# Two pieces of GpSimd work leave the expert layer's block of a two-layer decoder: a memset to the first stage, a weight split to behind the mixer's time steps

**Profile.** The page is one execution under the profiler, slowest core; times in us unless marked ns, Lnnn a source line. Parts: engine busy times, 40 slices in busy tenths (PEclk is TensorE's granted clock), DMA queues, the critical chain, the costliest instruction groups (busy, mean ns, idle before and its releaser), DMA issues. The chain is left out here.

```text
span 1343.6 us, 20256 instructions
## 1 busy us (share of the span) xinstructions
PE 1191.8 (89%) x6224; PEld 900.0 (67%) x6224; DVE 840.6 (63%) x1465; ACT 688.5 (51%) x1450; POOL 783.5 (58%) x638
## 2 busy tenths in 40 slices
PE   7898785879999999999946999999999999999834
PEld 4676343657777777777735777777777777777623
DVE  2466464666866877778566646464646465656586
ACT  0476121455537347265314857575757575757432
POOL 1690047537769678694137848484858585756150
PEclk9699897899999999999977999999999999999956
DMA  9100000212222112120006001010101010200010
GB/s 355 54 2 2 1 1 0 78 31 64 71 70 70 62 55 86 62 70 31 31 18 214 19 32 48 24 54 23 55 19 59 16 62 16 62 0 31 0 36 31
DMA packets 29335, 67.79 MB, mean 50 GB/s; under 512 B 4656, under 2 KB 6384, under 8 KB 26736
## 3 DMA queue, kind: packets, MB, share of 16 engines
q1 hardware_dynamic: 27856, 64.51, 14.8%
q10 hardware_dynamic: 1440, 2.79, 0.6%
HBM read 66.04 MB, written 1.25 MB: 50 GB/s over the span
## 5 line engine op out<-in xcount | busy, mean ns | idle before, releaser
L76 PE MATMUL ps<-xT_hi,mx_win_hi 128*128 128x512 f32 x320 | 136.8, 428 | 4.7 <-DVE mx_xc L1159 4.7
L1159 DVE SCALAR_TENSOR_TENSOR mx_xc<-ps,mx_convw,mx_xc 128x510 f32<-128x510 f32 x144 | 107.1, 745 | 35.6 <-ACT mx_xc L1065 22.9
L77 PE MATMUL ps<-xT_rest,mx_win_hi 128*128 128x512 f32 x320 | 127.1, 397 | 0.0
L78 PE MATMUL ps<-xT_hi,mx_win_rest 128*128 128x512 f32 x320 | 127.1, 397 | 0.0
L1647 DVE CUSTOM_DVE_ANT_0 xa_neg<-ps,xa_nmask 128x512 f32<-128x512 f32 x128 | 88.3, 690 | 58.9 <-PE ps L78 56.4
L91 POOL TENSOR_TENSOR mx_win_hi<-mx_win,zero 128x512 fp32r<-128x512 f32 x80 | 91.3, 1142 | 57.5 <-DMA mx_win<-in_win 57.4
L93 POOL TENSOR_TENSOR mx_win_rest<-mx_win,mx_win_hi 128x512 fp32r<-128x512 f32 x80 | 117.0, 1463 | 6.3
L1563 ACT ACTIVATE xa_prob<-xa_neg,xa_nmax 128x512 f32<-128x512 f32 x128 | 92.6, 723 | 53.1 <-DVE xa_nmax L1647 52.7
L1630 DVE TENSOR_TENSOR xa_neg_rest<-xa_neg,xa_sq_hi 128x512 fp32r<-128x512 f32 x48 | 51.1, 1065 | 82.6 <-ACT xa_sq_hi L1548 82.6
L1660 DVE TENSOR_TENSOR xa_probT_rest<-ps,xa_probT_hi 128x512 fp32r<-128x512 f32 x128 | 87.5, 684 | 15.4 <-ACT xa_probT_hi L1573 14.9
L91 POOL TENSOR_TENSOR mx_wout_hi<-mx_wout,zero 128x512 fp32r<-128x512 f32 x32 | 40.6, 1268 | 84.4 <-DMA mx_wout<-in_wout 84.4
(11 more groups left out here) (287 smaller groups left out, 3443.7 us busy)
## 6 DMA issues: line engine op xcount, KB each, us to landing
mx_win<-in_win SPq DMA_DIRECT2D x80, 256.0 KB, 2.6
xa_win<-in_xwin SPq DMA_DIRECT2D x48, 256.0 KB, 2.6
mx_wout<-in_wout SPq DMA_DIRECT2D x8, 1024.0 KB, 4.8
xa_wout<-in_xwout SPq DMA_DIRECT2D x8, 1024.0 KB, 4.7
ctx<-in_ctx SPq DMA_DIRECT2D x1, 2048.0 KB, 13.9
xa_ctxT<-in_ctxT SPq DMA_DIRECT2D x2, 1024.0 KB, 8.2
wqkv<-in_wqkv ACTq DMA_DIRECT2D x4, 384.0 KB, 7.4
xT<-in_xT SPq DMA_DIRECT2D x4, 256.0 KB, 7.4
```

The source lines that it names most:

```text
L76: pe.matmul(out, a_hi, b_hi, start=start and n == 0, stop=False)
L77: pe.matmul(out, a_hi, b_lo, start=False, stop=False)
L78: last = pe.matmul(out, a_lo, b_hi, start=False, stop=stop and n == len(terms) - 1)
L1159: dve.scalar_tensor_tensor(out=acc[:, :, n:], in0=src[:, :, 0:S - n], scalar=s.convw[:, bass.ds(g, 1), j, KC - 1 - n], in1=acc[:, :, n:], ...
```

**Timings so far.**

| what | value |
|---|---|
| time, median of 3 | 1343.78 us (1340.38 to 1344.49) |
| the profiled execution's own time | 1345.4 us |
| its span | 1343.6 us |
| TensorE busy | 1191.8 us (89%) |
| VectorE, ScalarE, GpSimd busy | 840.6, 688.5, 783.5 us |
| memset of `cum_rows`, in the expert block at 187.01 us | 5.21 us |
| GpSimd idle before its first work of the second block (at 43.70 us) | 37.28 us |
| the expert block's first instruction, the mixer's first instruction | 186.93, 228.06 us |

**Reference program.**

```python
x = _layernorm(x + attn0(x)); x = _layernorm(x + fake_quant(x) @ fake_quant(ctx))
x = _layernorm(x + x @ W_base.T + b_base + lora_of_top2_experts(x))      # the expert layer
x = _layernorm(x + mixer(x))
...
# mixer: 64 heads of 64, 8 groups, convolution of 4 taps, state of 128
proj = einsum('bld,pd->blp', x, in_proj_w)          # gate, x/B/C, dt
xBC = silu(causal_conv(hbc))                        # 4 taps
dt_p = softplus(dt + dt_bias); dA = exp(dt_p * -exp(A_log))
state = state * dA_t + dtx_t * B_t;  y_t = state . C_t      # scan over 256 tokens
yn = (yg * rsqrt(mean(yg*yg) + EPS)) * norm_weight * silu(gate)
out = einsum('bli,di->bld', yn, out_proj_w)
```

**Change tried.** The memset of rows 0 to 63 of `cum_rows` goes from the head of GpSimd's work in the expert layer's block to the end of its work in the first block (`attention_qkv`). The split of group 0's output weight goes from the end of GpSimd's work in the expert layer's block into the mixer, ahead of its first turn and behind a wait for the last of VectorE's time steps (`parted` at 5). The operations and their sizes stay the same.

```diff
--- before.py
+++ after.py
@@ -216,7 +216,7 @@
                 sp.wait_ge(stored, 16 * TT)
 
 
-def attention_qkv(nc, m, ps, a, loads_sync, loads_scalar):
+def attention_qkv(nc, m, ps, a, s, loads_sync, loads_scalar):
 
     with ExitStack() as c:
         sem = lambda s: c.enter_context(nc.semaphore(f"qkv_{s}"))
@@ -307,6 +307,7 @@
             pool.memset(a.v[:], 0.0).then_inc(v_zero, 1)
             pool.wait_ge(v_zero, 1)
             pool.memset(a.v[:, :, :, HD0:HD0 + 1], 1.0).then_inc(v_zero, 1)
+            pool.memset(s.cum_rows[0:64], 0.0).then_inc(s.zeroed, 1)
 
 
 def attention_heads(nc, m, ps, a):
@@ -564,7 +565,7 @@
             a.v = sba("att_v", [P, TT, NKV0, 32])
             a.o = sba("att_o", [P, TT, D])
             a.oT = sba("att_oT_all", [P, KD, T])
-            attention_qkv(nc, m, ps, a, loads_sync, loads_scalar)
+            attention_qkv(nc, m, ps, a, s, loads_sync, loads_scalar)
             attention_heads(nc, m, ps, a)
             attention_turn_out(nc, m, ps, a)
 
@@ -713,15 +714,12 @@
 
 
 def start_mixer_splits(pool, m, s):
-    pool.memset(s.cum_rows[0:64], 0.0).then_inc(s.zeroed, 1)
     pool.wait_ge(m.ld_dt, 80)
     split(pool, m, s.wdt[:].rearrange("p k n -> p (k n)"), s.wdt_hi[:].rearrange("p k n -> p (k n)"),
           s.wdt_rest[:].rearrange("p k n -> p (k n)"), s.wdt_cut, s.wdt_split, 0)
     for j in range(NT1):
         pool.wait_ge(s.ld_win[j], 16)
         split_tile(pool, m, s, 0, j)
-    pool.wait_ge(s.ld_wout, 16)
-    split_wout(pool, m, s, 0)
 
 
 def place_mixer_tables(act, m, s):
@@ -1043,6 +1041,9 @@
                     pool.wait_ge(s.ld_wout, 16 * (g + 1))
                     split_wout(pool, m, s, g)
 
+            pool.wait_ge(d.parted, 5)
+            pool.wait_ge(s.ld_wout, 16)
+            split_wout(pool, m, s, 0)
             turn(0, True, False)
             with pool.Fori(1, G1 - 1) as g:
                 turn(g, False, False)
```

**Forecast.** The prediction took GpSimd to bound the kernel where the change acts, in the expert layer's block. Its sum was 1343.8 - 5.5 (block end) - 6 (mixer) = 1332 us, range 1326 to 1339.

**Outcome.** The kernel now needs 0.5% less time.

The changed kernel takes 1335.97 us (median of 9 runs, 1333.17 to 1338.3) against 1340.83 us for the kernel before (9 runs, 1339.38 to 1344.99). The two medians differ by 4.9 us, a quotient of 0.9964. The ratio that comes with an interval is 0.995 (95% from 0.9935 to 0.9966), and by it the kernel takes 6.7 us less; so the gain is 5 to 7 us.

A forecast was written before the change was run, and what follows sets the result against it.

The forecast's parts named there:

- GpSimd bounded the expert block, and VectorE would take over: Expert layer's block: GpSimd's last split ends it at 226.94 us; without moved work GpSimd ends near 212, VectorE sets the end.
- The forecast for the block: Expert layer's block: its end comes 4.4 + 5.2 - 4 = about 5.5 us earlier.
- VectorE's end moves both ways: Expert layer's block: normalisations and small operations end VectorE about 5 us earlier; earlier splits slow sums and routing, 4 us.
- its 5.21 us among the work that leaves the block: Expert layer's block: memset and four output weight splits leave, GpSimd ends about 15 us earlier; memset falls into first-stage idle time.
- The parting steps stand free in the mixer: 3.6 us: Mixer: GpSimd's splits no longer run beside VectorE's four steps of parting, about 3.6 us less.
- the mixer's first group was to give 6 us: Mixer: 3.6 us from the parting steps and another 2.4 us from TensorE's clock, together 6 us.
- a clock that TensorE keeps: Mixer's first taps: with a wait of about 1 us, not 4.70, TensorE may keep its clock, another 2.4 us.
- The way to the other side, a backlog of GpSimd that reaches group 1: Mixer: group 1's first tiles come 10 us late, early contention cancels the block's gain; about 1348 us, chance of slower 0.02.

**Why the prediction was right, and its sum too large.**

**The main cause.** The time fell by 0.5% (6.7 us by the ratio, 4.9 by the medians) because the split of the first output weight left the expert layer's block, whose end GpSimd had set, and because GpSimd now waits for VectorE's time steps before it splits anything in the mixer. With the split's move and its wait alone the kernel took 0.9946 of the time before, with the memset moved too 0.995, with the memset's move alone 0.9988. In the traces 5.15 us come from the expert block (from its first instruction to the mixer's first 35.97 us, not 41.12) and 2.4 us from the mixer's first group (67.10 us from the mixer's first instruction to group 1's first taps, not 69.47); 0.6 us of these 7.5 is lost again before the layer norm behind the mixer, which comes 515.4 us behind the expert block's start before and 508.5 after. The prediction said 1332 us, 11.8 less than the 1343.8 it started from; measured were 1335.97 us, inside its range of 1326 to 1339. As a saving, that range was 5 to 18 us, and the measured 5 to 7 us stand at its small end. Part of the closeness of 1332 and 1336 is luck: nine runs of the kernel before have a median 3 us under the three that the prediction started from.

**GpSimd bounded the expert block, and VectorE would take over.** Right. Before, GpSimd ended at 226.94 us and VectorE at 222.55; after, GpSimd ends at 212.35 and VectorE at 220.59, and the mixer starts 1.07 us behind VectorE. The forecast for the block was 5.5 us, the traces show 5.15.

**VectorE's end moves both ways: 5.2 us gained at the layer norm, 4 us lost at the routing.** Right, with sizes of 4.5 us (from the last sum into `ln_z`, which opens the layer norm, to VectorE's end 13.64 us before, 9.12 after) and 3.8 us (from the block's start to that sum 21.97 us before, 25.78 after). The four normalisations fell from 5.23 to 1.92 us, since GpSimd had finished. Only 2.3 of these 3.3 us reached VectorE's end, because its last steps (`xT_rest`) then waited for ScalarE's `xT_hi`; the small steps ahead of them gave 2.2 us. The residual sums rose from 2.92 to 4.29 us, the routing's end came 2.4 us later, and TensorE, after a wait of 2.20 us, ran its next four products in 3.23 us instead of 1.93. So of the 3.8 us some 2.4 are waiting on GpSimd and 1.3 are TensorE's clock. That clock loss is no fixed cost: two other kernels with the same work in this block (the changed one without the split's wait, and the one with the taps ahead of the tokens' time steps) had their slow stretch at its head, beside VectorE's sums, and took 34.70 us for the block, not 35.97. The block was 6.4 us shorter there than before, so it is partly chance that 5.15 us came so close to 5.5. The memset did not slow the residual sums (2.91 us beside it) and a split did (4.29). By the Trainium skill, page "SBUF — State Buffer", section "Who interferes with whom", a VectorE instruction with two SBUF inputs contends with a GpSimd instruction that reads SBUF and not with one that only writes it; the trace agrees. The same section counts casts and `tensor_scalar` with the operations that can contend, under conditions on their operands; the trace agrees there too, with a cast of 1.40 us beside a split and 0.42 without, and with the normalisations.

**The memset.** The prediction counted its 5.21 us among the work that leaves the block, and gave it no price of its own. The runs give it next to none: with the memset moved alone the ratio is 0.9988, with an interval that ends at 1, and on top of the split's move it gives nothing that can be measured (0.9946 without it, 0.995 with it). This memset is work that VectorE did not feel. Taking it away from the head of the block let the splits, which VectorE did feel, start 5 us earlier, beside the routing. So the memset's 5.21 us left GpSimd's share of the block, and nearly nothing of it was saved.

**The parting steps stand free in the mixer: 3.6 us.** Right: the steps that part the sums took 2.76 us, not 6.16, so 3.4 us. With both moves but without the wait for the last step they took 6.81 us, and the kernel took 0.9997 of the time before (0.9979 to 1.0014). So the wait is worth most of the gain: 6.3 us by the ratios, 4.6 by the medians. Before the change and without the wait it was the splits of group 1's tiles that met these steps, so what the wait does here is to hold these back. The wait alone, with the output weight's split left in the expert block, was not run; so how far the two add up is not shown.

**The step that failed: the mixer's first group was to give 6 us, and gave 2.4.** The prediction let the parting's 3.6 us pass on in full and added 2.4 us for a clock that TensorE keeps. Three things took most of the rest.
- A wait that had been hidden. VectorE also needs ScalarE's `dt_tok` before its first taps. Before, it was ready 2 us ahead of the slow parting's end; now VectorE waits 1.48 us for it, so the taps start only 1.5 us earlier in the mixer and not 3.6. With that wait moved behind the taps, TensorE's wait fell from 2.92 to 0.92 us, and from `dt_raw` (the first step on the dt products) to the score product (`mx_xc` by `mx_xc`) it took 35.57 us and not 37.16.
- The products of the time steps ended 0.3 us later, counted from the mixer's start.
- The clock gave and took. TensorE did keep its clock behind the shorter wait: the next tile came 3.9 us earlier, 2.4 of it by the clock, as forecast. The prediction had tied this to a wait of about 1 us, and it came at 2.92 us, so that part is in some measure luck. But the score products ran at half clock in the trace after, and at full clock in the trace before, behind the same wait of 3.74 us (0.9 us), and the last 32 products of `mx_decay` by `mx_dtx` in that group took 5.13 us and not 4.50 (0.6 us). That took back 1.5 us. It is not shown that the change did this: with the memset moved alone, the mixer's code is that of before, and there too the clock was 0.50 at this place. In five of the six traces it was 0.50 to 0.58 there; the one at 1.00 is that of the kernel before.

Rows of two stretches of TensorE each, the products behind the wait for the first taps and the score products; columns are the stretch, its length, busy time and count, granted clock, DMA share and GB/s. First the kernel before, then the changed one:

```profile
core 0: us, PE busy (x), PEclk, DMA share, GB/s
246.00:252.00 6.00, 5.77 (x15) 0.54 0.29 71
273.80:276.30 2.50, 1.97 (x12) 1.00 0.00 0
```

```profile
core 0: us, PE busy (x), PEclk, DMA share, GB/s
238.00:244.00 6.00, 5.68 (x24) 1.00 0.45 103
263.50:266.30 2.80, 2.74 (x9) 0.55 0.00 0
```

The clock is at 0.54 and 1.00 before, and at 1.00 and 0.55 after.

**The way to the other side, a backlog of GpSimd that reaches group 1.** It did not come. The split costs GpSimd 9.5 us (234.55 to 244.04), it then works through the waiting tiles without a gap, and still waits 9.36 us for the last one.

**What to carry to other kernels.**

When the end of a block is set by an engine that prepares things for later, ask not only how much work to take out of it but which work the other engines feel: here splits of the weights made VectorE's residual sums 1.5 times as long, and its parting subtractions, normalisations and casts 2 to 3.3 times, and a memset did not. Put the felt work where the other engine was seen not to feel it (here beside taps that read PSUM), with an explicit wait in front of it; the same move without the wait gained nothing clear of noise. And when a chain gets shorter, look up which other waits the next instruction has, since the next one was 1.5 us behind.

**What the runs showed that was not expected.**

- A small VectorE operation can take as long as a whole GpSimd operation: a subtraction on 8 elements for each partition took 1.22 us beside a split of 1.27 us.
- TensorE's slow stretches move from kernel to kernel although the code around them is the same. The router's 32 products at the head of the expert block took 3.94 us in three of the six traces and about 5.58 us in the other three. The 23 runs of the kernel before spread over 7 us, and the 10 of the one whose split has no wait over 9 us, so a term of 2 us is hard to read from a few total times. A stretch of the trace shows it better, as long as TensorE's clock in that stretch is compared too.
